# Reordered setup, batch-first output rows and an earlier weight transpose in a four-stage conditional residual kernel

### What does this kernel compute?

```python
# x: (64 batches, 32 channels, 512 steps)
K = 2 * einsum('hn,hnl->hl', Ct, exp(dtA * arange(512))).real       # one kernel per channel
x = x + mask(len_conv) * (causal_conv(x, K) + x * D)
m = mean over t < len_gate of x                                     # per batch and channel
x = x + x * sigmoid(conv5_over_channels(m, conv_w))
delta = lora_B @ lora_A * 0.5
w_eff = quantise((weight + delta) / exp(scale_log), codebook) * exp(scale_log) + delta
x = x + x @ w_eff.T
out = x + einsum('bct,bcd->bdt', x, cond_W[cond])                   # a 32 x 32 matrix per batch
```

### What does the change do?

In the setup TensorE now transposes x groups as they land, with the lora products (now in two PSUM banks that were idle, psX) and D's row between them; the selection product comes behind the products that make K, and without the product that added the identity (GpSimd adds 1 to the diagonal instead). The five shift matrices are made on VectorE. The matrices' columns, and with them the output rows, go batch first. GpSimd writes the masked products with c innermost, in four buffers for two, and the means read them so. The weight is transposed and split between pairs 11 to 15 of the convolution, weff comes before the merges from pair 6 on, and g_lo is made in the final stage. The fifth group of the final stage uses a bank of its own (psX[0]).

```diff
-X_BEFORE_SIN_V, X_BEFORE_COEFS = 4, 8
-MERGES = (1, 1, 1)
-CATCH_UP = 12
+X_AT = (4, 6, 10, 14)
+X_EVAC_AT = (1, 4, 6, 10, 14)
+MERGES = (2, 2, 2)
+PARTS = (0, 1, 2)
+TURN_WEFF, LOWER_WEFF = 11, 12
+CATCH_UP = 11
...
-        mtmp = fU[:, :, :, :].rearrange("p k h a -> p k (h a)")
+        mtmp = [fU[:, k, :, :].rearrange("p h a -> p (h a)") for k in range(2)]
+        mtmp += [tV[:, k * H // 2:(k + 1) * H // 2, :].rearrange("p h r -> p (h r)") for k in range(2)]
...
-        o_rows = out.rearrange("(g b) h l -> g h b l", b=GB)
+        o_rows = out.rearrange("(g b) h l -> g (b h) l", b=GB)
-        o_banks = (psX[0], psX[1], psA, psB)
+        o_banks = (psX[1], psA, psB, psX[0])
...
-            return max(0, min(g - NB + 1 + max(0, g - CATCH_UP), g - 1))
+            return max(0, min(g - NB + max(0, g - CATCH_UP), g - 1))
+        def y_bank(g, step):
+            return psX[0] if g == NB else psC[(g + step - (g > NB)) % NB]
...
+            pool.wait_ge(S["sel_sb"], 2)
+            g.tensor_scalar(wsel[:, ::H + 1], wsel[:, ::H + 1], 1.0, None, ALU.add).then_inc(S["sel_eye"], 1)
             for i in range(NPAIR):
                 pool.wait_ge(S["conv_used"], i + 1)
-                if i >= 2:
-                    pool.wait_ge(S["mean_part"], i - 1)
+                if i >= 4:
+                    pool.wait_ge(S["mean_part"], i - 3)
                 g.tensor_tensor(
-                    mtmp[:, i % 2, :].rearrange("p (n h b) -> p n h b", h=2, b=GB), pair, ...
+                    mtmp[i % 4].rearrange("p (g h b c) -> p c g h b", h=2, b=GB, c=NC), xT[:, :, :, 2 * i:2 * i + 2, :], ...
...
             # ScalarE, in the convolution
+                if i == 2:
+                    for k in range(2):
+                        act.wait_ge(S["sel_done"], k + 1)
+                        a.copy(wsel[:, k * 512:(k + 1) * 512], psX[k][0:B, :]).then_inc(S["sel_sb"], 1)
...
+                if i >= LOWER_WEFF:
+                    mt_upper(i - LOWER_WEFF)
...
             # VectorE
-                v.tensor_reduce(msum[...], mtmp[:, i % 2, :].rearrange("p (c g n) -> p g n c", c=NC, g=NG), AX_X, ALU.add)
+                v.tensor_reduce(msum[...], mtmp[i % 4].rearrange("p (g n c) -> p g n c", c=NC, g=NG), AX_X, ALU.add)
...
             dve.wait_ge(S["dlt_ready"], 1)
+            for t in range(4):
+                weff(t)
+            parts = len(PARTS)
             for i in range(merged, NPAIR):
-                if i - merged < 4:
-                    weff(i - merged)
                 merge(i)
-                if i >= REDUCE_LAG:
-                    mean_part(i - REDUCE_LAG)
-                if MATRICES < i <= MATRICES + GB:
-                    matrices_lower(i - MATRICES - 1)
+                mean_part(parts)
+                parts += 1
+                if i >= LOWER_WEFF:
+                    mt_lower(i - LOWER_WEFF)
...
                     y_lower(g)
+                if g == 1:
+                    for b in range(GB):
+                        matrices_lower(b)
...
             # TensorE, setup
+            for g in range(X_AT[0]):
+                x_transposes(g)
+            pe.wait_ge(S["params"], 1)
+            param_transpose(3, psA[:, 0:H]).then_inc(S["params_T"], 1)
+            for g in range(X_AT[0], X_AT[1]):
+                x_transposes(g)
+            pe.wait_ge(S["lbT_sb"], 1)
+            pe.wait_ge(S["params"], 2)
+            param_transpose(2, psB[:, 0:H]).then_inc(S["params_T"], 1)
             delta(0)
             delta(1)
+            for g in range(X_AT[1], X_AT[2]):
+                x_transposes(g)
+            d_at_zero()
             delta(2)
-            pe.wait_ge(S["params"], 1)
-            param_transpose(3, psA[:, 0:H]).then_inc(S["params_T"], 1)
             delta(3)
-            pe.wait_ge(S["params"], 2)
-            param_transpose(2, psB[:, 0:H]).then_inc(S["params_T"], 1)
-            ...
-            for i in range(2):
-                m.matmul(psX[i][0:B, :], onehot[:, :], wall[:, i * 512:(i + 1) * 512], start=True, stop=False)
-                m.matmul(psX[i][0:B, :], ones[0:1, 0:B], ivec[:, i * 512:(i + 1) * 512], start=False, stop=True).then_inc(S["sel_done"], 1)
-            for g in range(X_BEFORE_COEFS):
+            for g in range(X_AT[2], X_AT[3]):
                 x_transposes(g)
-            pe.wait_ge(S["sel_sb"], 1)
+            pe.wait_ge(S["delta_sb"], 3)
             pe.wait_ge(S["params"], 3)
             param_transpose(0, psX[0][:, 0:H])
             param_transpose(1, psX[0][:, H:2 * H]).then_inc(S["params_T"], 1)
-            d_at_zero()
-            for g in range(X_BEFORE_COEFS, NG):
+            for g in range(X_AT[3], NG):
                 x_transposes(g)
...
             # TensorE, behind the products that make K
+            for i in range(2):
+                m.matmul(psX[i][0:B, :], onehot[:, :], wall[:, i * 512:(i + 1) * 512], start=True, stop=True).then_inc(S["sel_done"], 1)
...
             for i in range(NPAIR):
-                if i == NPAIR - 1:
-                    weff_transposes(0)
+                if i >= TURN_WEFF and i < TURN_WEFF + NC:
+                    weff_transposes(i - TURN_WEFF)
...
-            for c in range(1, NC):
-                weff_transposes(c)
...
             def mix(g, part=ALL, step=0):
...
+                if g == 0:
+                    pe.wait_ge(S["g_hi_ready"], GB)
+                    pe.wait_ge(S["g_lo_ready"], GB)
```

More of the change, by code:

```diff
@@ L176, in cond_resid_kernel @@
             "lbT_done lbT_sb delta_done delta_sb dlt_ready sel_oh sel_done sel_sb sel_written sel_loaded "
-            "xt_done slot_ready slot_done turned_first turned conv_done conv_used "
-            "nrm_sb init codes_ready weff wT_done mt_hi_sb mt_lo_sb masks own_ready slots_sb masked mean_part warm ivec_ready shifts_ready g_hi_ready g_lo_ready hi_ready lo_ready ymean gsum_ready gmean_ready taps_ready chan gate_th gated y_hi_sb o_sb_act "
+            "xt_done drow_zero slot_ready slot_done turned_first turned conv_done conv_used "
+            "nrm_sb init codes_ready weff wT_done mt_hi_sb mt_lo_sb masks own_ready slots_sb masked mean_part warm sel_eye shifts_ready g_hi_ready g_lo_ready hi_ready lo_ready ymean gsum_ready gmean_ready taps_ready chan gate_th gated y_hi_sb o_sb_act "
             "y_done y_sb o_done o_sb").split()}
@@ L221, in _ @@
             sp.dma_start(kpad[:, L:PAD], zpad[:, :]).then_inc(S["pad_written"], 16)
[L223 to L228, removed]
             sp.wait_ge(S["pad_written"], 16)
@@ L236, in _ @@
                 sp.dma_start(hank[:, i % NSLOT, :, :], hankel_rows(i)).then_inc(in_hank[i % NSLOT], 16)
+                if i == 6:
+                    sp.wait_ge(S["sel_eye"], 1)
+                    sp.dma_start(wsel_dram[:, :], wsel[:, :]).then_inc(S["sel_written"], 16)
+                if i == 9:
+                    sp.wait_ge(S["sel_written"], 16)
+                    for b in range(GB):
+                        sp.dma_start(wrows[b:P:GB, :, :], bass.AP(wsel_dram, b * H * H, [[H, H], [GB * H * H, NG], [1, H]])
+                                     ).then_inc(S["sel_loaded"], 16)
             for g in range(NG):
@@ L271, in _ @@
             g.tensor_scalar(last_a[:, :], ramp[:, 0:AS], float(AS - 1), None, ALU.is_equal).then_inc(S["consts"], 1)
[L273 to L278, removed]
+            pool.wait_ge(S["drow_zero"], 1)
             pool.wait_ge(S["in_d"], 16)
@@ L358, in delta_evac @@
                 act.wait_ge(S["delta_done"], t + 1)
-                a.copy(dlt[:, t, :], psC[t][:, :]).then_inc(S["delta_sb"], 1)
+                a.copy(dlt[:, t, :], psX[t % 2][:, :]).then_inc(S["delta_sb"], 1)
             act.wait_ge(S["lbT_done"], 1)
             a.mul(lbT[:, :], psB[0:R, :], 0.5).then_inc(S["lbT_sb"], 1)
+            for g in range(X_EVAC_AT[0]):
+                x_evac(g)
             act.wait_ge(S["tanh_in"], 1)
             a.activation(pm[:, 7, :], pm[:, 0, :], ACT.Tanh, scale=0.5).then_inc(S["tanh_done"], 1)
-            delta_evac(0)
-            delta_evac(1)
+            for g in range(X_EVAC_AT[0], X_EVAC_AT[1]):
+                x_evac(g)
             act.wait_ge(S["trig_in"], 1)
@@ L369, in _ @@
             a.activation(pm[:, 5, :], pm[:, 4, :], ACT.Sin).then_inc(S["trig_done"], 1)
-            delta_evac(2)
-            delta_evac(3)
-            act.dma_start(cwt[:, :], bass.AP(conv_w.tensor, 0, [[0, P], [1, TAPS]])).then_inc(S["in_cw"], 16)
+            for g in range(X_EVAC_AT[1], X_EVAC_AT[2]):
+                x_evac(g)
+            delta_evac(0)
             act.wait_ge(S["sinU_in"], 1)
@@ L377, in _ @@
             a.activation(sU[:, 1, :, :], fU[:, 1, :, :], ACT.Sin, scale=-TWO_PI).then_inc(S["sin_done"], 1)
-            for i in range(2):
-                act.wait_ge(S["sel_done"], i + 1)
-                a.copy(wsel[:, i * 512:(i + 1) * 512], psX[i][0:B, :]).then_inc(S["sel_sb"], 1)
-            for g in range(X_BEFORE_SIN_V):
+            delta_evac(1)
```

(96 more changed lines are left out.)

20 lines of the change are left out of this document (6 added, 14 removed).

### Where does the old version spend its time?

How to read it: one execution, slowest core, us unless ns; L and a number is a source line. 1 busy time by engine, 2 the same in 40 slices (tenths; PEclk the granted TensorE clock), 3 DMA queues, 4 the chain that set the end, 5 groups by cost and what they waited for, 6 DMA issues and landing times.

```text
span 153.7 us, 2090 instructions
## 1 busy us (share of the span) xinstructions
PE 134.8 (88%) x711; PEld 108.9 (71%) x711; DVE 116.6 (76%) x236; ACT 69.5 (45%) x114; POOL 44.4 (29%) x63
## 2 busy tenths in 40 slices
PE   0289999999219999999999859999999999999991
PEld 0132219789119999999999748888888888888890
DVE  0499999299966999999999999946975555564461
ACT  1218526948795651668998371006111122211131
POOL 7952993003000541476777660000000000000000
PEclk9999999968956999999999978999999999999999
DMA  1999773400299966267340000000031212223313
GB/s 11 229 357 389 260 263 79 67 1 4 78 311 272 278 229 220 98 188 260 141 140 0 0 0 0 4 0 0 0 137 68 73 68 80 108 85 137 137 68 137
DMA packets 14588, 19.12 MB, mean 124 GB/s; under 512 B 5571, under 2 KB 5731, under 8 KB 14579
## 3 DMA queue, kind: packets, MB, share of 16 engines
q1 hardware_dynamic: 13020, 18.83, 37.2%
q10 hardware_dynamic: 1558, 0.18, 0.8%
HBM read 14.47 MB, written 4.54 MB: 124 GB/s over the span
## 4 chain that ended last, share of the span: by engine, by line
PE 62%; DVE 25%; ACT 5%; DMA 2%; SPq 1%; issue 1%; ACTq 0%; DVEq 0%
PE psC L922 11%; PE psC L925 10%; PE psC L930 10%; DVE w_in L728 8%; PE psC L833 8%; DVE xT L692 7%; PE psC L824 5%; DVE quant L700 4%; ACT nrm L397 3%; PE psC L910 3%; DVE g_lo L745 3%; PE psX L860 2%; DMA lb<-in_L_cond_lora_B_dram 2%; PE psX L861 2%; DVE quant L724 2%; DVE msk L697 2%
## 5 line engine op out<-in xcount | busy, mean ns | idle before, releaser
L910 PE MATMUL psC<-xT,toep 128*128 128x256 f32 (+3 forms) x256 | 40.8, 323 | 5.3 <-ACT toep L424 5.3
L910 PEld LDWEIGHTS psC<-xT,toep 128*128 128x128 f32 x256 | 38.6, 198 | 7.4 <-issue 5.5
L325 POOL TENSOR_TENSOR fU<-xT,mask 128x512 f32<-128x512 f32 x16 | 24.9, 1553 | 28.0 <-DVE xT L692 15.3
L922 PE MATMUL psC<-mt_hi,x_hi 128*128 128x512 f32 (+1 forms) x68 | 24.8, 409 | 2.2 <-ACT x_hi L404 2.2
L449 ACT ACTIVATE y_hi<-psC,gate 128x512 fp32r<-128x512 f32 (+1 forms) x17 | 11.0, 665 | 34.3 <-PE psC L930 34.1
L792 DVE SCALAR_TENSOR_TENSOR y_lo<-psC,gate,y_hi 128x512 fp32r<-128x512 f32 (+1 forms) x17 | 12.2, 716 | 18.1 <-ACT y_hi L449 18.1
L925 PE MATMUL psC<-mt_lo,x_hi 128*128 128x512 f32 (+1 forms) x68 | 23.5, 383 | 0.0
L427 ACT COPY toep<-hank 128x1024 f32<-128x1024 f32 x15 | 15.8, 1051 | 4.6 <-PE psC L910 2.4
L922 PEld LDWEIGHTS psC<-mt_hi,x_hi 128*128 128x128 f32 x68 | 13.8, 205 | 5.5 <-ACT x_hi L404 2.5
L728 DVE TENSOR_REDUCE w_in<-fU 128x128 f32<-128x512 f32 x16 | 16.8, 1058 | 0.4 <-issue 0.4
L930 PE MATMUL psC<-mt_hi,x_lo 128*128 128x512 f32 (+1 forms) x68 | 17.1, 378 | 0.0
(11 more groups left out here) (217 smaller groups left out, 179.3 us busy)
## 6 DMA issues: line engine op xcount, KB each, us to landing
hank<-kpad SPq DMA_DIRECT2D x16, 512.0 KB, 4.3
xrows<-in_x_dram SPq DMA_DIRECT2D x16, 256.0 KB, 5.1
out_dram<-osb SPq DMA_DIRECT2D x8, 256.0 KB, 2.4
out_dram<-quant SPq DMA_DIRECT2D x8, 256.0 KB, 2.4
w_in<-in_L_cond_weight_dram SPq DMA_DIRECT2D x1, 1024.0 KB, 9.4
wsel_dram<-wsel SPq DMA_DIRECT2D x1, 256.0 KB, 2.9
wrows<-wsel_dram SPq DMA_DIRECT2D x4, 64.0 KB, 2.4
lb<-in_L_cond_lora_B_dram SPq DMA_DIRECT2D x1, 128.0 KB, 3.4
```

The lines of the kernel that those rows point to most:

```text
L325: g.tensor_tensor(mtmp[:, i % 2, :].rearrange("p (n h b) -> p n h b", h=2, b=GB), pair, mask2[:, :, :].rearrange("p c (g b) -> p (c g) b", ...
L910: last = m.matmul(psC[i % 4][:, o:o + n], toep[:, i % NSLOT, j, d * P:(d + 1) * P], xh[:, 0:n // GB, :], start=(d == 0), stop=(d == NC - 1 ...
L922: m.matmul(psC[(g + step) % NB][:, part], rows(x_hi, g, c), mt_hi[:, c, part], start=(c == 0), stop=False)
```

### How long did it take before?

| what | before |
|---|---|
| time, median of 3 runs | 155.44 us (155.09 to 156.21) |
| the profiled execution: time, span | 155.79 us, 153.7 us |
| busy: TensorE, VectorE, ScalarE, GpSimd | 134.8, 116.6, 69.5, 44.4 us |
| one-hot selection on TensorE, lines 860 and 861 | 3.9 and 3.8 us busy |
| lora products, line 824 | 7.5 us busy |
| transposes of x, line 833 | 11.7 us busy (64) |
| merges, line 692 | 16 of 720 ns |
| dense 128x512 scaled copy on ScalarE (y_hi, line 449) | 690 ns each |
| granted TensorE clock, mean; at 40 to 48 us | 0.956; 0.64 |

### What did the forecast say?

TensorE's ordered work was taken to bound the setup, TensorE and VectorE in turns the convolution. Span 153.7 - 4 (setup) - 3 (convolution) = 146.7 us, plus about 1.9 between span and time: 148.6 us, range 145.3 to 152.3.

### Faster or slower?

Faster: a run takes 4.8% less time than it did.

| what | before | after |
|---|---|---|
| time, median of 4 runs | 155.82 us (155.09 to 157.26) | 148.43 us (147.82 to 149.30) |
| profiled execution: time, span | 155.79, 153.7 us | 148.57, 145.8 us |
| convolution starts | 45.35 us | 38.85 us |
| final stage starts | 89.93 us | 82.45 us |

The changed kernel takes 0.952 of the time (95% interval 0.943 to 0.961). Ratios here leave out runs that lie about 1.5% or more above the fastest of their kernel, while medians do not.

The account below looks back on a forecast made before the run.

Parts of the forecast that it names:

- Products that make K follow the factors at once: Setup, TensorE: kernel products directly behind VectorE's factors, first half done near 33.4 instead of 37.9 us; convolution starts near 41.3.
- Coefficients (the transposed parameters that VectorE's factors are made from) near 30 us: Setup, TensorE: transposes behind lora products, fourteen turns and D's row come near 30 us, about as before (29.73); factors not earlier.
- The one-hot selection as a cost in front: Setup, TensorE: the selection, 7.7 us, stood ahead of the kernel products; it goes behind them, halved.
- The convolution bound by TensorE: Convolution: once VectorE is relieved, TensorE sets the length, 41.5 us against 44.6 before, 3 us less.
- its length: Convolution: 4.4 us first pair, fifteen at about 2.25, 2 of weight turns, 1.3 of last merge and cast: 41.5 us.
- VectorE's relief: Convolution, VectorE: dense means about 700 ns for 1058 save some 5 us, and 4.6 us of g_lo leave the stage.
- The forecast way to end slower: Convolution, GpSimd: strided mask writes stretch 1.95 to 3.5 us, pacing merges to about 91 us; time 158 us; slower 0.09.
- Final stage about even: Final stage, TensorE-bound at 64 us: spare bank for the fifth group and g_lo at the second group about cancel.

### Why was the prediction right in its sum and wrong in its split?

The main cause is the new setup, and in it above all the new order of TensorE's program. With the new setup alone and everything else as before, the kernel took 149.68 us (0.966 of before) and its span fell by 6.3 us; with the old setup and everything else changed it took 153.88 (0.983), 1.5 us of span. With the new setup, but the lora products and the turns of x (its transposes) in TensorE's old order, it took 152.77, and 3.7 of the 6.3 us of span were lost again.

The change as a whole took 7.9 us off the span and came to 148.43 us. The forecast of 148.6 us with a range of 145.3 to 152.3 held, but its parts were 4 us for the setup, 3 for the convolution and 0 for the final stage; measured were 6.5, 1.0 and 0.4. That the sum came within 0.2 us was luck: the misses had opposite signs, and 0.9 us more lay between span and time than was assumed.

- **Products that make K follow the factors at once: right.** They had ended at 38.8 us behind turns of x, 4.5 us after VectorE's last factor; now TensorE waits for each factor and ends at 33.5. That is 5.3 of the setup's 6.5 us.
- **ScalarE between those products and the convolution: put at nothing.** It scaled all sixteen pieces of the weight ahead of the first Toeplitz block (4.78 us) and now scales twelve (3.61). From the end of the products to the first pair of channels it took 6.56 us before and 5.35 now, the other 1.2 us of the setup; both chains of waits run through these pieces, though no run moved them alone.
- **Coefficients (the transposed parameters that VectorE's factors are made from) near 30 us, no earlier than before: wrong, and the step that cost the split most.** They came at 27.68 for 29.73 us. The terms named (from 7.5 us: 7.5 of lora products, 10.5 of turns, 1.9 of D's row) add up to 27.4; 30 held 2.6 us that no row stood for. And 7.5 was itself the old order's length: in the new order the lora products took about 5.0, or 4.0 where the clock stayed up. The start, 8.77 us, and the turns, some 11.6, were a little longer than was put.
- **The one-hot selection as a cost in front: half right.** Its move behind the products that make K, with the other engines' new setup but lora products and turns in the old order, gave 2.6 us of span at 152.77 us. Put back ahead of the coefficients in the changed kernel it left the time at 148.87. It is cheap once turns of x run ahead: its records then took 0.48 us for 0.86, and with the new setup alone TensorE had waited 1.11 us until GpSimd had the coefficients.
- **What the prediction did not see: the old order ran TensorE's first products at half rate.** With sixteen useless transposes in the old kernel's waits for lora_B, and no other change, the lora products fell from 0.91 to 0.47 us a record (two records make a product), the convolution started 4.1 us earlier in the traced run, and the kernel took 152.06, 152.54, 154.85 and 157.20 us against a median of 156.42. In the new order turns of x do that filling and are work that has to be done anyway. With lora first and fourteen turns between it and the coefficients the kernel stayed at 152.60. How the 6.3 us divide between the rate, the overlap of turns with waits, the selection and ScalarE is not fixed to a number, for they overlap: by traced spans the selection's move gave 2.6, that with fourteen turns ahead 3.6, the filled wait 3.5.
- **The convolution bound by TensorE: right; its length: a term mis-sized.** A pair of channels was put at 2.25 us of TensorE. From 43 us on it took 2.41; fifteen times the difference is 2.4 us. The trace before had it already: from 49.76 to 86.2 us fifteen pairs, 2.43 each, one group of weight turns included. TensorE's part of the stage in fact grew from 40.85 to 42.15 us, as the weight's turns came into it; what fell was the tail from its last pair to the final stage, from 3.7 to 1.45 us.
- **VectorE's relief: right in size, worth little.** A sum fell from 1058 to 671 ns, as forecast at about 700. Reading with a stride again, the changed kernel had 6 us more of VectorE and took 148.75 us, 0.3 more, within the spread of the runs. All of the change but the setup was worth 1.5 us of span. The Trainium skill, page SBUF — State Buffer, section "Door 1: The DMA port swizzle", has a note that accesses which each cross into another 16-byte line pay a penalty; the traces agree for the sums (1061 ns with the stride, 671 without, in the changed kernel) and for g_hi on ScalarE (1247 and 722), and hardly for GpSimd's mask (1300 and 1220).
- **The forecast way to end slower** (GpSimd's strided write stretches to 3.5 us and paces the merges) did not happen: the mask took 1300 ns for 1553, and 1220 when it was written densely again in the changed kernel.
- **Final stage about even: close.** TensorE lost 1.36 us waiting for g_lo and won 1.5 in its first sixteen products, which took 4.00 for 5.55 us: the wait ahead of them was 1.47 us for 2.23, and the granted clock there 1.00 where before it showed 0.50 from 90 to 92 us. The time stood 2.8 us above the profiled span where 1.9 were assumed.

### What carries over to other kernels?

Before pricing a reordering, take an engine's durations under the order to come: a lora product whose two records took 0.91 us each at the start of the program took 0.47 each behind sixteen useless transposes, a trial of a few lines. Put transposes that must be done anyway into the first wait of TensorE. List what other engines do between the stage that moves and the next one: four pieces of ScalarE's work put behind the first block were 1.2 us here. Where two engines share a stage, count what the second can save down to the first one's own pace, read from the trace (2.43 us a pair here), and no further.

### What did the runs show of the hardware?

The granted clock of the trace reads 1.00 from 8 to 24 us in the kernel before, yet the lora records took 0.91 us, about twice the 0.47 to 0.50 of the runs with transposes ahead. In the run with the filled wait the selection's records, at a granted 0.50, took 0.86 us, as they did before at a granted 1.00. So the length of a known product tells the level better than the table does at the start of a program. In each of these traces the first change on record is a rise to 1.00 (at 28.57 us before, 14.65 in the changed kernel, 8.27 with the filled wait), and it came while transposes ran; ahead of it nothing is on record. From there on the lengths fit: before, the transposes of x start every 0.21 us up to 28.48 and every 0.11 from 28.63. The Trainium skill, page "TensorE: Matmul & The Clock Gate", section "What's actually happening", says that the throttled state is the default and that activity releases it; the filled wait agrees (0.91 to 0.47). The Trainium skill, in the section "Seeing it yourself" of the same page, warns that the gate's trace records have been unreliable on trn2; here only the stretch ahead of the first record misleads (1.00 beside 0.91 us).

The level also fell to 0.50 while TensorE was busy. With the filled wait it stood there from 16 to 20 us, in the middle of the selection, with the last pause of 1.63 us ended at 13.22. In the changed kernel TensorE had been busy since 11 us when it fell; it stood at 0.50 from 22 to 26.5 us, and the second four lora records took 3.02 us, where another run of the same order up to there had 1.98.
